# Between the two stages: four buffers for the low images, both roundings on ScalarE, column tiles among them, and the batch-norm weights prepared in another order

**Profile.** The page is one execution under the profiler, slowest core; times in us unless marked ns, Lnnn a source line. Parts: engine busy times, 40 slices in busy tenths (PEclk is TensorE's granted clock), DMA queues, the critical chain, the costliest instruction groups (busy, mean ns, idle before and its releaser), DMA issues.

```text
span 6917.4 us, 141133 instructions
## 1 busy us (share of the span) xinstructions
PE 6153.7 (89%) x46582; PEld 4951.3 (72%) x46582; DVE 5361.0 (78%) x10321; ACT 5144.1 (74%) x7335; POOL 1087.0 (16%) x554
## 2 busy tenths in 40 slices
PE   1888886599999999999999999999999999999998
PEld 1666662377777777777777777777777777777776
DVE  3777755588888888888888888888888888888887
ACT  5888851277777777777777777777777777777776
POOL 7999941200000000000000000000000000000000
PEclk8888888899999999999999999999999999999998
DMA  7888832333333333333333333333333333333332
GB/s 287 299 301 299 298 122 97 138 103 114 114 114 114 114 114 114 114 114 114 114 114 114 114 114 114 114 114 114 114 114 114 114 114 114 114 114 114 114 114 95
DMA packets 529058, 945.37 MB, mean 137 GB/s; under 512 B 380944, under 2 KB 414832, under 8 KB 496240
## 3 DMA queue, kind: packets, MB, share of 16 engines
q1 hardware_dynamic: 495616, 936.28, 38.5%
q10 hardware_dynamic: 33280, 8.39, 0.5%
q0 software_dynamic: 112, 0.05, 0.0%
HBM read 622.70 MB, written 321.91 MB: 137 GB/s over the span
## 4 chain that ended last, share of the span: by engine, by line
issue 56%; PE 17%; DVE 11%; POOL 11%; ACT 4%; DMA 1%; DVEq 0%; POOLq 0%; SPq 0%; ACTq 0%
POOL arena L516 8%; PE pair L1728 5%; DVE arena L1191 3%; PE pair L1769 2%; PE pair L1805 2%; DVE arena L1289 2%; PE pair L1795 2%; DVE arena L1225 1%; PE pair L1841 1%; DVE arena L1372 1%; PE pair L1827 1%; DVE arena L1346 1%; ACT arena L792 1%; POOL arena L520 1%; ACT arena L769 1%
## 5 line engine op out<-in xcount | busy, mean ns | idle before, releaser
L1728 PE MATMUL pair<-turn,arena 128*128 128x164 f32 x8192 | 1262.0, 307 | 4.9 <-DVE arena L1225 3.5
L1728 PEld LDWEIGHTS pair<-turn,arena 128*128 128x128 f32 x8192 | 1153.5, 190 | 123.2 <-issue 109.3
L1795 PEld LDWEIGHTS pair<-arena,dft_col 64*128 64x128 f32 x8192 | 932.0, 227 | 337.6 <-issue 183.0
L1795 PE MATMUL pair<-arena,dft_col 64*128 64x256 f32 (+1 forms) x8192 | 1132.5, 441 | 3.6 <-ACT arena L792 2.6
L1769 PE MATMUL pair<-dft_row,arena 128*128 128x128 f32 x8192 | 1031.2, 279 | 114.9 <-ACT arena L764 114.9
L1769 PEld LDWEIGHTS pair<-dft_row,arena 128*128 128x128 f32 x8192 | 954.3, 192 | 133.3 <-ACT arena L764 125.8
L1191 DVE SCALAR_TENSOR_TENSOR arena<-arena,pair 128x1024 f32<-128x1024 f32 x512 | 624.5, 1220 | 421.3 <-PE pair L1701 410.2
L552 POOL TENSOR_TENSOR arena<-arena 128x1 f32<-128x1 f32 x128 | 70.4, 550 | 4329.7 <-DVE arena L1208 4329.7
L769 ACT ACTIVATE arena<-pair 128x1024 f32<-128x1024 f32 x512 | 517.0, 1010 | 276.1 <-PE pair L1769 276.1
L714 ACT ACTIVATE arena<-arena 128x1024 bf16<-128x1024 f32 x512 | 583.2, 1139 | 178.8 <-DVE arena L1191 178.8
L1289 DVE TENSOR_TENSOR arena<-arena 128x1024 f32<-128x1024 f32 x512 | 677.3, 1323 | 17.0 <-DVE arena L1283 0.2
(11 more groups left out here) (233 smaller groups left out, 9946.2 us busy)
## 6 DMA issues: line engine op xcount, KB each, us to landing
arena<-in_x SPq DMA_DIRECT2D x256, 2048.0 KB, 7.7
out<-arena SPq DMA_DIRECT2D x512, 512.0 KB, 4.1
arena<-low SPq DMA_DIRECT2D x768, 68.0 KB, 2.5
low<-arena SPq DMA_DIRECT2D x96, 256.0 KB, 2.0
map_turn<-arena SPq DMA_DIRECT2D x256, 64.0 KB, 1.5
arena<-map_turn SPq DMA_DIRECT2D x1024, 16.0 KB
col_sums<-arena ACTq DMA_DIRECT2D x32, 256.0 KB, 3.9
arena<-col_sums SPq DMA_DIRECT2D x128, 64.0 KB, 3.8
```

What stands on the lines that cost most here:

```text
L1728: ins = mm(at_, X[u][:, (c0 + c) * P:(c0 + c + 1) * P], turn[:, :], start=True, stop=True)
L1795: ins = mm(dst[:, :, low_:32], dft_col[s, w], AH[s, 8 * k:8 * k + 8, t, 0:32 - low_], start=(low_ == 0), stop=(low_ == 1))
```

**Starting point.**

| what | value |
|---|---|
| time, median of 3 runs | 6924.72 us (6923.56 to 6925.41) |
| profiled execution | 6919.25 us, span 6917.4 us |
| TensorE busy | 6153.7 us (89% of the span) |
| VectorE, ScalarE, GpSimd busy | 5361.0, 5144.1, 1087.0 us |
| addition of the last covariance ends | 1064.94 us after the span's start |
| row sums of `oall` on VectorE (2 instructions) | 13.77 us from 1065.09 us |
| mean and square products (L1651, L1655) | 6.23 and 3.45 us |
| reciprocal of 128 x 1024 (L1111) | 6.56 us |
| cast to mid, 128 x 1024 (L1146) | 694 ns |
| addition of the shift, 128 x 512 (L1140) | 687 ns |
| 1200 to 1260 us: busy PE, DVE, ACT, POOL | 41.23, 36.60, 11.64, 23.36 us |
| 1200 to 1260 us: granted TensorE clock, DMA share, rate | 1.00, 0.45, 165 GB/s |
| 1260 to 1320 us: granted TensorE clock, DMA share, rate | 0.90, 0.46, 167 GB/s |

**Task.**

```python
# layer 0, on the group-normed x
xr = x.reshape(b, c, PH, fh, PW, fw).mean(axis=(3, 5))       # 16 x 16
...                                                          # q, k, v, softmax over 256 places, 8 heads
out = out.transpose(0, 1, 3, 2).reshape(b, TD, PH, PW)       # TD = 256
out = jax.image.resize(out, (b, TD, h, w), method='bilinear')
out = jnp.einsum('bchw,oc->bohw', out, w_proj)
mean = out.mean(axis=(0, 2, 3), keepdims=True)
var = out.var(axis=(0, 2, 3), keepdims=True)
out = (out - mean) * jax.lax.rsqrt(var + EPS_BN)
out = out * bn_gamma[None, :, None, None] + bn_beta[None, :, None, None]
...
x = x + _L0_conv_ref(_gn(x), ...)
x = x + _L1_conv_ref(_gn(x), ...)
```

**Change tried.** The parts `ylow` and `part` have four buffers for two. ScalarE does the rounding to mid as well as to hi; VectorE keeps the additions and the first subtraction. A column tile follows each pair of low halves on TensorE and ScalarE, for all sixteen ahead of the low images. The loops over images of this stretch are written out. The loads of `wp`, `wide`, `bgam` and `bbet` wait for the last squares and folds of stage one, not for its last covariance, and these buffers lie in the space of the input tiles. The row sums `osum` are taken in six parts, four of them among the last heads. The column products use the unscaled weights and are scaled after; the order on VectorE and TensorE within the batch norm is another.

```diff
+        wp = carve(2 * CH).rearrange("p (o c) -> p o c", o=2)
+        wide = carve(512)
+        bgam, bbet = carve(CH), carve(CH)
+        osum = carve(2 * B * PW).rearrange("p (o n) -> p o n", o=2)
+        assert at[0] <= mark + XR * PIX
...
-        ylow = [carve(CH) for _ in range(2)]
-        part = [[carve(CH, BF16) for _ in range(3)] for _ in range(2)]
+        ylow = [carve(CH) for _ in range(4)]
+        part = [[carve(CH, BF16) for _ in range(3)] for _ in range(4)]
...
# SyncE
-            sp.wait_ge(vector_image_end.sem, vector_image_end.at(B - 1, "cov"))
-            sp.wait_ge(tensor_image_end.sem, tensor_image_end.at(B - 1, "cov"))
-            sp.wait_ge(tensor_head.sem, tensor_head.at(B * PAIRS - 1, "out"))
-            sp.wait_ge(scalar_head.sem, scalar_head.at(B * PAIRS - 1, "exp"))
+            sp.wait_ge(scalar_squares.sem, scalar_squares.at(B * TPB - 1, "sq"))
+            sp.wait_ge(pool_fold.sem, pool_fold.at(B * TPB - 1, "fours"))
             sp.dma_start(wp, a["w_proj_t"].rearrange("(o p) c -> p o c", p=P)).then_inc(wpl, 16)
...
# GpSimd
+            for n in range(2 * B):
+                pool.wait_ge(scalar_mid.sem, scalar_mid.at(n, "mid"))
+                pool.tensor_tensor(part[n % 4][2], ylow[n % 4], part[n % 4][1], op=ALU.subtract).then_inc(pool_low.done("lo"), 1)
...
# ScalarE
+            def low_hi(n):
+                act.wait_ge(vector_add.sem, vector_add.at(n, "c1"))
+                if begun(n - 4):
+                    act.wait_ge(lows[n % 4], 16 * (6 * (n // 4)))
+                act.activation(part[n % 4][0], ylow[n % 4], ACT.Copy).then_inc(scalar_low.done("hi"), 1)
+
+            def low_mid(n):
+                act.wait_ge(vector_low.sem, vector_low.at(n, "rest"))
+                act.activation(part[n % 4][1], ylow[n % 4], ACT.Copy).then_inc(scalar_mid.done("mid"), 1)
...
+            for n in range(2 * B):
+                low_hi(n)
+                if begun(n - 1):
+                    low_mid(n - 1)
+                if n % 2 == 1 and begun(n - 3):
+                    low_columns(n // 2 - 1)
+            low_columns(2 * TPB - 1)
+            low_mid(2 * B - 1)
...
# VectorE
+            def osum_part(k):
+                o, (b0, b1) = k % 2, ((0, 7), (7, 14), (14, 16))[k // 2]
+                dve.tensor_reduce(osum[:, o, b0 * PW:b1 * PW].rearrange("p (b w) -> p b w", w=PW),
+                                  oall[:, o, b0:b1, :].rearrange("p b (h w) -> p b w h", h=PH),
+                                  axis=AX.X, op=ALU.add).then_inc(vector_bn.done(f"osum{k}"), 1)
...
                 for p in (1, 2):
                     if h:
                         head_max(b - 1, p)
+                    if not q:
+                        osum_part(p - 1)
...
             image_period(B, 0, q=False, l=False, l2=False)
+            osum_part(3)
...
-            for o in range(2):
-                dve.tensor_reduce(osum[:, o, :].rearrange("p (b w) -> p b w", b=B), oall[:, o, :, :].rearrange("p b (h w) -> p b w h", h=PH),
-                                  axis=AX.X, op=ALU.add).then_inc(vector_bn.done(f"osum{o}"), 1)
+            osum_part(4)
+            osum_part(5)
...
+            dve.wait_ge(tensor_sums.sem, tensor_sums.at(0, "z"))
+            for o in range(2):
+                dve.tensor_tensor(wp[:, o, :], wp[:, o, :], bgam, op=ALU.mult).then_inc(vector_bn.done(f"wscale{o}"), 1)
+            dve.tensor_copy(ob[0], oall[:, :, 0, :]).then_inc(vector_ob.done("ob"), 1)
...
-                dve.tensor_tensor(ylow[k], ylow[k], part[k][0], op=ALU.subtract).then_inc(vector_low.done("rest"), 1)
-                dve.wait_ge(vector_low.sem, vector_low.at(n, "rest"))
-                dve.tensor_copy(part[k][1], ylow[k]).then_inc(vector_low.done("mid"), 1)
+                dve.scalar_tensor_tensor(ylow[n % 4], ylow[n % 4], 1.0, part[n % 4][0], op0=ALU.mult,
+                                         op1=ALU.subtract).then_inc(vector_low.done("rest"), 1)
...
+                if b == 0:
+                    column_rows()
+                for n in (2 * b, 2 * b + 1):
+                    low_add(n)
+                    if begun(n - 1):
+                        low_rest(n - 1)
...
# TensorE
+            pe.wait_ge(vector_bn.sem, vector_bn.at(0, "wscale1"))
+            for b in range(B):
+                low(2 * b)
+                low(2 * b + 1)
+                if b > 0:
+                    low_columns(b - 1)
+            low_columns(2 * TPB - 1)
```

More of the change, by code:

```diff
@@ L175, in build @@
         turn = sb("turn", TURN)
-        half = sb("half", 3)
+        half = sb("half", 4)
         argw = sb("argw", P)
@@ L229, in build @@
         at[0] = mark
+        wp = carve(2 * CH).rearrange("p (o c) -> p o c", o=2)
[3 more added lines that the diff above has]
+        assert at[0] <= mark + XR * PIX
         omean = carve(2)
-        wp = carve(2 * CH).rearrange("p (o c) -> p o c", o=2)
         zw = carve(2 * CH).rearrange("p (o c) -> p o c", o=2)
         wm = carve(2 * CH).rearrange("p (o c) -> p o c", o=2)
-        bmean, bvar, bgam, bbet = carve(CH), carve(CH), carve(CH), carve(CH)
+        bmean, bvar = carve(CH), carve(CH)
         ob = [carve(2 * LOW).rearrange("p (o l) -> p o l", o=2) for _ in range(2)]
-        ylow = [carve(CH) for _ in range(2)]
-        part = [[carve(CH, BF16) for _ in range(3)] for _ in range(2)]
+        ylow = [carve(CH) for _ in range(4)]
+        part = [[carve(CH, BF16) for _ in range(3)] for _ in range(4)]
         ones = carve(P)
-        osum = carve(2 * B * PW).rearrange("p (o n) -> p o n", o=2)
         zc = [carve(CH) for _ in range(2)]
-        wide = carve(512)
         colu = [carve(8 * W) for _ in range(4)]
@@ L291, in build @@
         scalar_low = steps("scalar_low", ["hi"])
+        scalar_mid = steps("scalar_mid", ["mid"])
         vector_pool = steps("vector_pool", ["pool", "cols", "sum"])
@@ L309, in build @@
         wpl = sem("projection_landed")
-        vector_bn = steps("vector_bn", ["ones", "osum0", "osum1", "omean0", "omean", "zw0", "zw1", "zw2", "zw3", "wm0", "wm1",
-                                   "mean0", "mean1", "e0", "e1", "msq", "var", "eps", "rstd", "scale", "ms", "shift", "wscale0", "wscale1"]
-                          + [f"zc{k}" for k in range(4)])
+        vector_bn = steps("vector_bn", [f"osum{k}" for k in range(4)] + ["eps", "ones", "osum4", "osum5", "omean0", "omean", "wm0", "wm1",
+                                   "zw0", "zw1", "zw2", "zw3", "mean0", "mean1", "msq", "var0", "var1", "rstd", "scale",
+                                   "wscale0", "wscale1", "ms", "shift"]
+                          + [f"zs{k}" for k in range(4)] + ["zc0", "zc1"])
         tensor_bn = steps("tensor_bn", ["z", "mean", "sq"])
-        scalar_bn = steps("scalar_bn", ["std"])
+        scalar_bn = steps("scalar_bn", ["std0", "std1"])
         vector_ob = steps("vector_ob", ["ob"])
         vector_add = steps("vector_add", ["c0", "c1"])
-        vector_low = steps("vector_low", ["rest", "mid"])
+        vector_low = steps("vector_low", ["rest"])
         pool_low = steps("pool_low", ["lo"])
@@ L321, in build @@
         tensor_low = steps("tensor_low", ["y"])
-        lows = [sem(f"low_parts{k}_stored") for k in range(2)]
+        lows = [sem(f"low_parts{k}_stored") for k in range(4)]
         x_landed = sem("tile_landed")
@@ L401, in _ @@
             sp.dma_start(bbet, a["bn_beta"].partition_broadcast(P)).then_inc(bnl, 16)
-            with sp.Fori(0, B) as b:
+            for b in range(B):
                 for k in range(2):
@@ L408, in _ @@
                         elif s == 1:
-                            sp.wait_ge(vector_low.sem, vector_low.at(n, "mid"))
+                            sp.wait_ge(scalar_mid.sem, scalar_mid.at(n, "mid"))
                         else:
                             sp.wait_ge(pool_low.sem, pool_low.at(n, "lo"))
-                        dst = low3[s, :, bass.ds(b * TPB, TPB)]
-                        src = part[k][s].rearrange("p (t c) -> p t c", t=TPB)
-                        sp.dma_start(dst[16 + k * P:16 + (k + 1) * P], src).then_inc(lows[k], 16)
+                        dst = low3[s, :, b * TPB:(b + 1) * TPB]
+                        src = part[n % 4][s].rearrange("p (t c) -> p t c", t=TPB)
+                        sp.dma_start(dst[16 + k * P:16 + (k + 1) * P], src).then_inc(lows[n % 4], 16)
                         if k == 0:
-                            sp.dma_start(dst[0:16], src[0:16]).then_inc(lows[k], 16)
+                            sp.dma_start(dst[0:16], src[0:16]).then_inc(lows[n % 4], 16)
                         else:
-                            sp.dma_start(dst[272:288], src[112:128]).then_inc(lows[k], 16)
-            sp.wait_ge(lows[0], 16 * (6 * B))
-            sp.wait_ge(lows[1], 16 * (6 * B))
+                            sp.dma_start(dst[272:288], src[112:128]).then_inc(lows[n % 4], 16)
+            for j in range(4):
+                sp.wait_ge(lows[j], 16 * (6 * B // 2))
```

(141 more changed lines are left out.)

**Outcome.** Run time went down by 0.7%.

The changed kernel takes 6877.51 us (median of four runs, 6873.76 to 6880.0); the kernel before took 6925.07 us beside it (6923.56 to 6928.07). The ratio is 0.993, 95% interval 0.9913 to 0.9948: faster by 47.6 us, where 82 us was forecast. The profiled executions differ by 42.0 us (spans 6917.4 and 6875.4 us).

What follows compares the result with a forecast made beforehand. Store-recycled buffers were taken to bound the low images, then TensorE at 124 us. Savings of 61 us (columns, low images) and 30 us (batch norm), less 1 and a longer drain, gave 82 us: 6843 us, range 6825 to 6872.

Steps and rivals of the forecast that it cites:

- 82 us won between the two main stages: Between last covariance and last store of low images: 61 and 30 us saved, less 1, with a drain some microseconds longer.
- 61 and 30 us saved: Between the stages: 61 us saved in column tiles and low images, 30 us in batch norm (29 us for 59).
- a longer drain: At the end of the low images: the drain grows by some microseconds, taken off the saving.
- code placement: Stage two, not edited: 2% slower per tile from another clock or code placement, +110 us, 6953 us; slower had chance 0.02.
- TensorE would be the next: Low images: with four buffers, store round trips cost 3.3 us a half, so TensorE's 3.44 us a half bounds.
- 124 us with all sixteen: Low images and columns on TensorE: 32 times 3.44 us plus 16 column matmuls at 0.86 us, for 192 us before.
- 7 for the start and the clock: Low images: 3 us for VectorE making column rows ahead of the first addition, 4 us for clock and fill.
- about 3.4 us a half: Low images: VectorE's need for each image half, before its 0.69 us cast goes to ScalarE.
- Batch norm: Between the stages: 29 us for 59, with load gone, row sums mostly moved out, means and column products overlapped.
- z products: First part of the batch norm sum: counted at 9.5 us of 29, with means overlapping them.
- row sums among the last heads: Stage one's end: the 13.8 us row sums leave the stretch but for 1.7 us; the last costs about 1 us.
- The milder case: Low images: stores at the old loop's 167 GB/s would cap the stretch near 190 us, giving 6893 us; no chance stated.

**Why the prediction was wrong.**

The forecast was 6843 us (6825 to 6872) from 82 us won between the two main stages; the time was 6877.5 us.

The main cause of the gap: the change moved the code of VectorE's stage-two loop to a place where each turn loads instructions again, and stage two, not edited, went from 5597.9 to 5639.1 us. Ten one-column memsets on VectorE (writes of zero to a buffer that nothing reads) ahead of that loop, which do nothing but move it, brought the changed kernel to 6833.8 us beside 6920.5 us for the kernel before, with stage two back at 5597.6 us and the packets of the queue that carries instructions back from 329 to 24. Seventy of them put into the kernel before, which move its loop to the same place, made its stage two slow in the same way: 5631.0 us and 327 packets, beside 5594.1 us and 22 packets with 62.

The step that failed is the last of the sum: 61 and 30 us saved, less 1 and less a longer drain (some 8 us by the sum; the drain is the time from the last low product to the last store), "82 us, 6843 us". It carries the gain of the middle to the end over a stage two of 5,590 us that is taken as unchanged. The prediction did name "code placement" as the strongest way to the other side, but as a remote case of +110 us outside the range. It happened at 41 us, which is half of the gain. The diff had the sign of it: it writes out loops of several engines ahead of a loop that runs for four fifths of the time. The length of that loop's code and its place in the program could have been counted. That the new place would be a slow one was not to be read from the rows before.

Step by step, the rest of the prediction held:

- Two buffers recycled by stores were the bound of the low images, and TensorE would be the next: right as far as the whole goes. ScalarE's 130.1 us of waiting for stores are gone, and TensorE's chain has no gap from 1097 to 1222 us. No run took the four buffers without the rounding moved to ScalarE, so their shares are not told apart. From the first low product to the last it is 124.8 us, with fourteen of the sixteen column tiles inside (122.1 us at the forecast's prices); the forecast had 124 us with all sixteen, plus 7 for the start and the clock. Of those 7 us about 3 were spent, in the first two images (16.66 us, where four halves at 3.44 us make 13.8); after that the granted clock is 1.00, from 1110 to 1200 us. The drain took 14.2 us. Columns, low images and drain took 194.8 us before (1124.67 to 1319.49 us) and take 139.0 us after: 55.8 us saved, for 61 less the 8 of the drain, 53.
- Luck helped there. The prediction had VectorE at about 3.4 us a half, less 0.69 for the cast given away; VectorE was busy 29.91 of 30 us from 1170 to 1200 us, which is about 3.85 us in each 3.86 us of a half and its share of a column tile. TensorE stayed the limit only narrowly.
- Batch norm, from the last covariance to the first column or low product: 59.7 us before, 28.3 us after, 31.5 us saved for 30. Neither the row sums nor the load of the weights is in the new chain of this stretch, as forecast. The z products, the first of the batch norm on TensorE, were counted at 9.5 us as in the kernel before and took 7.13 us: the granted clock was 1.00 from 1069.1 to 1076.2 us, right behind the covariance, and 0.74 from 1070.6 to 1080.2 us in the kernel before, behind the pause for the load.
- The row sums among the last heads cost about 0.6 us for 1. The last covariance does end 4.1 us later (1069.1 for 1064.9 us), but 3.5 of these were there already at the last image's normalisation (1020.15 for 1016.64 us) and in the last squares of the input (937.9 for 934.3 us), ahead of any changed work. The kernel before with 70 memsets, whose stage one is the old one, has that normalisation at 1020.16 us, so the 3.5 us are a difference between runs and not the change.
- The sum of the three is 55.8 + 31.5 - 4.1 = 83.2 us, for 82 forecast. That it came so close is luck in part: some 4 us more saved and 3 us more lost than forecast cancel.
- The milder case named against the forecast, that stores at the old loop's 167 GB/s would hold the new one near 190 us: not so. The rate rose to 270 GB/s in 1170 to 1200 us (167 GB/s in the old loop), and TensorE was busy for all 30 us.

**What to carry to other kernels.**

When an edit writes out a loop, or otherwise changes how many instructions an engine has ahead of a long loop, look at the long loop too: compare the place in the program at which it starts before and after, and the instruction queues on the page of the profile. If those carry hundreds of packets more, and an engine waits for "issue" at the loop's first instruction once per turn, the loop's place is the first suspect. A few idle instructions on that engine, ahead of the loop, test it and can give the loss back; here ten were worth 40 us. And when the gain of an edited stretch is carried to the end, give the stretches that are not edited a chance of their own to change.

**What the runs showed of the hardware that was not expected.**

- A VectorE loop of 266 instructions cost 41.2 us more over its 62 turns, 0.66 us a turn, by its place alone: ten idle instructions ahead of it took the loss away. In the kernel before, the same place cost 36.9 us (stage two 5631.0 us with 70 idle instructions, 5594.1 us with 62). VectorE stood still for 2.7 us at the branch back, but most of that was slack: the addition next in line otherwise waits up to 3.2 us for TensorE, and waited 0.44 us behind this stand.
- GpSimd and VectorE each took longer for the same work once both were busy in the low images. VectorE's copy of 128 x 512 took 0.42 us in the old loop and 1.50 us on average in the new one; the first subtraction, now written as a scalar-tensor-tensor, took 1.88 us for 1.27 us, and GpSimd's subtraction 2.37 us for 2.05 us:

```profile
1161.64 5.18 POOL L533 TENSOR_TENSOR arena<-arena 128x1024 bf16<-128x1024 f32 x2 [2.25 <-ACT arena L691]
```

```profile
1162.74 2.22 DVE L1170 COPY arena<-arena 128x512 f32<-128x512 f32 x1
...
1172.07 0.42 DVE L1170 COPY arena<-arena 128x512 f32<-128x512 f32 x1
```

The first copy lies inside the time of GpSimd's two subtractions and took 2.22 us. The second falls between two subtractions (one ends at 1171.06 us, the next starts at 1173.32 us) and took 0.42 us, as in the old loop. The Trainium skill's page "SBUF — State Buffer", section "SBUF: two separate sides", says that VectorE, in some of its instructions, and GpSimd share one pair of ports, held by one of them for a whole instruction. These lines agree, but no run here took GpSimd's work away. VectorE was busy 29.91 of 30 us from 1170 to 1200 us.
- Branch labels of the built program seem to take no place in instruction memory. The kernel before has eight more of them ahead of the loop than the changed one; 62 memsets bring its loop to the changed kernel's place with labels counted and 70 without, and only 70 made it slow.
